# Order of the small VectorE work in an attention set-up, and which of it releases ScalarE's exponentials

### What is the reference?

```python
# N = 2500 nodes, 40000 edges, 256 features
def gat_conv(x, W, al, ar, b, src, dst):          # H = 8 heads, D = 32, run twice
    h = (x @ W).reshape(N, H, D)
    el = jnp.einsum('nhd,hd->nh', h, al)
    er = jnp.einsum('nhd,hd->nh', h, ar)
    e = jax.nn.leaky_relu(el[src] + er[dst], 0.2)
    m = jax.ops.segment_max(e, dst, num_segments=N)
    ex = jnp.exp(e - m[dst])
    s = jax.ops.segment_sum(ex, dst, num_segments=N)
    out = jax.ops.segment_sum((ex / s[dst])[:, :, None] * h[src], dst, num_segments=N)
    return jax.nn.elu(out.reshape(N, H * D) + b)
...
def _gat_head(x, src, dst, Wh, ah, n_nodes):      # 4 heads of 64, run once, at the end
    h = x @ Wh
    s = (h @ a1)[src] + (h @ a2)[dst]
    e = jnp.exp(-jax.nn.leaky_relu(s, 0.2))
    rowsum = jax.ops.segment_sum(e, src, num_segments=n_nodes)
    hp = jax.ops.segment_sum(e[:, None] * h[dst], src, num_segments=n_nodes) / rowsum[:, None]
    return jax.nn.elu(hp)
...
# between them: layer norms, a linear layer, three mean-aggregating layers and a decoder
```

### What was edited?

The products that make `cB` and `cN` go from ahead of the first reductions to behind the semaphore that releases the transpose. The subtraction that makes `XC` itself now releases ScalarE's exponentials `U` and `V`; a new semaphore `s_tt`, set by the last operations on `tt` and `tt2`, releases the two of `F12`. The operations on `kap` move up between the others, and the scaling of `U` and `V` waits for two exponentials instead of four. All operations stay the same in number, size and engine.

```diff
@@ vector engine
                         ch(v.tensor_scalar(th(XC), cv, float(sgn), None, ALU.mult))
-                        ch(v.tensor_scalar(th(cB), cv, BIG, None, ALU.mult))
-                        if not split:
-                            ch(v.tensor_scalar(th(cN), cv, -BIG, None, ALU.mult))
                         ch(v.tensor_reduce(top1[:, nh:nh + 1], hmax[:, :], AX.X, ALU.max))
                         ch.wait()
...
                         v.sem_inc(s_top, 1)
+                        ch(v.tensor_scalar(th(cB), cv, BIG, None, ALU.mult))
+                        if not split:
+                            ch(v.tensor_scalar(th(cN), cv, -BIG, None, ALU.mult))
                         v.wait_ge(s_turn, 1)
...
-                        ch(v.tensor_tensor(th(XC), th(XC), A, ALU.subtract))
+                        v.tensor_tensor(th(XC), th(XC), A, ALU.subtract).then_inc(s_e, 1)
+                        ch(v.tensor_scalar(kap[:, :], most[:, nh:nh + 1], 1.0, None, ALU.max))
                         ch(v.tensor_tensor(th(tt), rv, A, ALU.add if sgn > 0 else ALU.subtract))
-                        ch(v.tensor_scalar(kap[:, :], most[:, nh:nh + 1], 1.0, None, ALU.max))
                         ch.wait()
+                        ch(v.reciprocal(kap[:, :], kap[:, :]))
...
-                        ch(v.reciprocal(kap[:, :], kap[:, :]))
                         ch.wait()
+                        ch(v.tensor_scalar(kap[:, :], kap[:, :], TOP * LO, None, ALU.mult))
                         for q in (tt, tt2):
-                            ch(v.tensor_scalar(q[:, TH - nh:TH], q[:, TH - nh:TH], padneg[:, 0:1], None, ALU.add))
+                            v.tensor_scalar(q[:, TH - nh:TH], q[:, TH - nh:TH], padneg[:, 0:1], None, ALU.add).then_inc(s_tt, 1)
                         ch.wait()
-                        v.tensor_scalar(kap[:, :], kap[:, :], TOP * LO, None, ALU.mult).then_inc(s_e, 1)
-                        v.wait_ge(s_ex, 4)
+                        v.wait_ge(s_ex, 2)
                         ch(v.tensor_scalar(U, U, kap[:, 0:1], None, ALU.mult))
@@ scalar engine
                         a.wait_ge(s_e, 1)
                         a.activation(U, XC[:, :], ACT.Exp).then_inc(s_ex, 1)
                         a.activation(V, XC[:, :], ACT.Exp, scale=SLOPE).then_inc(s_ex, 1)
+                        a.wait_ge(s_tt, 2)
                         a.activation(F12[:, 0, :], tt[:, :], ACT.Exp).then_inc(s_ex, 1)
```

More of the change, by code:

```diff
@@ L878, in attention @@
                     psM, psB = ph.ps("psM", [nh + 1, P]), ph.ps("psB", [P, nh + 1])
-                    s_vp, s_v, s_top, s_turn, s_dg, s_all, s_e, s_ex, s_one, s_F, s_hi, s_lo = (
-                        ph.sem(n) for n in ("vp", "v", "top", "turn", "dg", "all", "e", "ex", "one", "F", "hi", "lo"))
+                    s_vp, s_v, s_top, s_turn, s_dg, s_all, s_e, s_tt, s_ex, s_one, s_F, s_hi, s_lo = (
+                        ph.sem(n) for n in ("vp", "v", "top", "turn", "dg", "all", "e", "tt", "ex", "one", "F", "hi", "lo"))
                     block = ph.enter_context(nc.Block())
```

### What did one profiled run look like?

How to read it: one execution, slowest core, us unless ns; L and a number is a source line. 1 busy time by engine, 2 the same in 40 slices (tenths; PEclk the granted TensorE clock), 3 DMA queues, 4 the chain that set the end, 5 groups by cost and what they waited for, 6 DMA issues and landing times. The chain is left out here.

```text
span 2083.8 us, 62466 instructions
## 1 busy us (share of the span) xinstructions
PE 1690.7 (81%) x21608; PEld 1337.5 (64%) x21608; DVE 1561.6 (75%) x3518; ACT 1345.5 (65%) x2207; POOL 279.2 (13%) x446
## 2 busy tenths in 40 slices
PE   3988873899989739998992799998989985688883
PEld 1222222888989528898891577775548973688883
DVE  6999988899999889999997522222333257899996
ACT  0257546999999569999994622221113365899986
POOL 2555510566600000000000000000000000000000
PEclk9999997999999969999996999999999997799997
DMA  2000000001100000100101200000010010000002
GB/s 74 17 2 2 2 1 27 28 28 41 40 29 28 1 30 28 41 32 35 40 16 55 94 2 0 0 0 8 0 36 24 20 59 14 14 21 22 21 22 101
DMA packets 34806, 54.83 MB, mean 26 GB/s; under 512 B 10708, under 2 KB 26256, under 8 KB 34448
## 3 DMA queue, kind: packets, MB, share of 16 engines
q1 hardware_dynamic: 30992, 51.59, 7.5%
q0 software_dynamic: 3584, 0.06, 0.1%
HBM read 43.14 MB, written 8.49 MB: 25 GB/s over the span
## 5 line engine op out<-in xcount | busy, mean ns | idle before, releaser
L1106 ACT ACTIVATE Rm<-rows,cB 128x1280 bf16<-128x1280 f32 (+3 forms) x816 | 847.2, 1132 | 32.5 <-DVE Mn L1141 19.3
L1243 PE MATMUL ps<-R,M 128*128 128x132 f16 (+1 forms) x8640 | 684.5, 221 | 117.3 <-DVE Mn L1141 62.8
L1243 PEld LDWEIGHTS ps<-R,M 128*128 128x128 f16 x8640 | 545.6, 97 | 141.4 <-DVE M L1151 51.7
L1151 DVE TENSOR_TENSOR M<-Rm,C 128x1280 f16<-128x1280 bf16 (+3 forms) x816 | 528.4, 674 | 37.2 <-ACT Rm L1106 27.0
L1236 PE MATMUL ps<-HB,C 128*128 128x66 f16 x6400 | 304.1, 194 | 60.5 <-DVEq L1132 60.5
L1236 PEld LDWEIGHTS ps<-HB,C 128*128 128x128 f16 x6400 | 258.9, 98 | 60.7 <-DVEq L1132 60.7
L642 PE MATMUL acc<-ohc,ohl 128*128 128x500 f16 x806 | 216.2, 380 | 42.3 <-DVE ohl L596 33.4
L1154 DVE SCALAR_TENSOR_TENSOR M<-rows,cN,C 128x1280 f16<-128x1280 f32 (+1 forms) x144 | 217.2, 1509 | 0.0
L593 DVE TENSOR_SCALAR ohc<-cells,near 128x1000 f16<-128x1000 f16 x403 | 196.5, 488 | 17.1 <-PE acc L642 10.5
L642 PEld LDWEIGHTS acc<-ohc,ohl 128*128 128x128 f16 x806 | 52.9, 97 | 198.1 <-DVE ohl L596 161.9
L431 POOL DMA_INDIRECT wd<-wv,wi x112 | 135.2, 1207 | 151.3 <-issue 106.9
(11 more groups left out here) (296 smaller groups left out, 2257.5 us busy)
## 6 DMA issues: line engine op xcount, KB each, us to landing
rows<-rowd SPq DMA_DIRECT2D x32, 640.0 KB, 3.9
rows<-rowd SPq DMA_DIRECT2D x16, 320.0 KB, 3.4
xd<-R SPq DMA_DIRECT2D x4, 640.0 KB, 2.9
xr<-xd SPq DMA_DIRECT2D x20, 128.0 KB, 2.0
xd<-HB SPq DMA_DIRECT2D x1, 2560.0 KB
xr<-xd SPq DMA_DIRECT2D x5, 512.0 KB, 7.0
R<-in_x SPq DMA_DIRECT2D x1, 2432.0 KB
xr<-in_x SPq DMA_DIRECT2D x19, 128.0 KB, 2.0
```

The source lines that it names most:

```text
L1106: a.activation(Rm[:, s % SG, 0:wide(p)], rows[:, p % 2, 0:wide(p)], ACT.Relu, bias=cB[:, ds(h + s * nh, 1)]).then_inc(s_R, 1)
L1151: v.tensor_tensor(M[:, u, 0:wide(p)], Rm[:, u, 0:wide(p)], Cs, ALU.min).then_inc(s_M if s in ONE else s_cut, 1)
L1243: m = pe.matmul(region(p % 2, r), lhsT, rhs, start=split and opens and r % 3 == 0, stop=True, skip_group_check=True)
```

### What were the times without the change?

| What | Value |
|---|---|
| time, median of 3 (lowest to highest) | 2088.42 us (2086.89 to 2089.89) |
| the profiled execution: time, span | 2085.56 us, 2083.8 us |
| busy share: TensorE, VectorE, ScalarE, GpSimd | 81%, 75%, 65%, 13% |
| mean granted TensorE clock | 0.943 |
| set-up, first call: first VectorE operation to first operation of the long stage | 332.84 to 366.55 us |

### Faster or slower?

New time over old: 0.9984, so close to no change.

| | before | after |
|---|---|---|
| time, median of 20 runs (lowest to highest) | 2088.30 us (2085.58 to 2089.89) | 2084.85 us (2082.70 to 2086.47) |
| ratio to before, 95% interval | | 0.9984 (0.9978 to 0.9990) |
| the profiled execution: time, span | 2085.56 us, 2083.8 us | 2084.67 us, 2082.8 us |
| set-up, first `XC` product to first operation of the long stage, calls 1, 2, 3 | 33.7, 33.7, 35.8 us | 32.0, 32.1, 34.9 us |

The kernel is faster by 3.45 us (0.16%); the interval reaches from 2.1 to 4.6 us. The two profiled executions differ by less, 1.0 us of span, because the one of before was a quick one, 2.7 us under its median.

The account below looks back on a forecast made before the run. The prediction took VectorE's chain of small waiting operations to bound the set-up, and VectorE the stretch behind it. Twice 1.65 and once 1.2 us, summed as about 4.4 us, gave 2084.0 us, range 2081.6 to 2086.6 us.

Parts of the forecast that it names:

- The sum: Gains of the set-ups in all three calls: twice 1.65 and once 1.2, given as about 4.4 us or 0.21%.
- The main cause: Scaling of `U` and `V`: its idle wait goes entirely, L965 hides; about 1.25 us per 8-head call, 1.0 in the third.
- The products behind the turn: Two products ahead of the reductions fit into VectorE's transpose wait; 0.35 to 0.4 us per 8-head call, 0.2 in the third.
- The carrying to the end: From set-up to long stage: each 0.1 us off the chain starts the long stage 0.1 us sooner.
- The way to the other side: Long stage raises its clock some us later in each call, taking all back: about 2090 us; no chance of its own.

### Why was the prediction right or wrong?

The forecast was 2084.0 us with a range of 2081.6 to 2086.6; 2084.85 us were measured, faster by 3.45 us where 4.4 were forecast. That is 0.16%: the outcome lies within 0.2%, which had a chance of 0.45, and just misses the gain of over 0.2%, which had 0.52. The sum itself was slightly off: twice 1.65 and once 1.2 us make 4.5 us, not 4.4.

**The main cause holds.** The gain comes from VectorE's idle time in front of the scaling of `U` and `V`, 1.08 us in an 8-head call and 0.81 us in the third, which waited for four exponentials that all started late. It is gone in the trace after. In the trace before, from the subtraction on (the scaling followed at 339.56 us), and the third call's subtraction:

```profile
336.54 0.33 DVE L944 TENSOR_TENSOR XC<-XC,most 128x160 f32<-128x160 f32 x1
...
338.51 0.34 ACT L994 ACTIVATE weights<-XC 128x160 f32<-128x160 f32 x1 [3.51 <-DVE kap L965]
338.75 0.33 ACT L995 ACTIVATE weights<-XC 128x160 f32<-128x160 f32 x1
338.98 0.32 ACT L996 ACTIVATE F<-tt 128x160 f32<-128x160 f32 x1
339.20 0.32 ACT L997 ACTIVATE F<-tt 128x160 f32<-128x160 f32 x1
...
1755.66 0.24 DVE L944 TENSOR_TENSOR XC<-XC,most 128x80 f32<-128x80 f32 x1
```

From the subtraction to the scaling, the first and third call's 3.02 and 2.79 us became 1.70 and 1.75, that is 1.32 and 1.04 us for forecasts of 1.25 and 1.0. Two steps share it: with the wait for four put back alone, the first call's stretch is 2.50 us. Taken in this order, the earlier start and the moved `kap` give 0.52 us, and then the wait for two instead of four 0.80 us. The shares depend on the order: by an estimate from the rows above, the shorter wait alone would have let the scaling start when `V` was done at 339.08 us and not the last exponential at 339.52 us, a gain of 0.44 us; that was not tried.

**The products behind the turn.** Forecast 0.35 to 0.4 us in an 8-head call, by hiding them in the wait for the transpose with hardly any delay; the first call's stretch from `XC` to the subtraction fell from 3.70 to 3.30 us. The sum fits, but in part by luck. The products did delay what follows: the reduction behind them started 0.17 us after the transpose's end (334.85 to 335.02 us), where it had started 0.03 us after it, so the move gave about 0.28 us up to that reduction. The rest of the 0.40 us is TensorE's product `psB`, 0.56 us long in the trace before and 0.45 in the trace after. The transpose and this product in the trace before:

```profile
334.74 0.28 PE L916 MATMUL psM<-ident,top 128*9 128x128 f32 x1 [1.50 <-DVEq L935]
...
335.73 0.56 PE L919 MATMUL psB<-dg,one 9*128 9x9 f32 x2 [0.72 <-DVE dg L939]
```

The product's length goes with the granted clock, which falls at about this point: 0.50 on the mean over the product before, 0.65 after. In the second call the product took 0.56 us at 0.50 in both traces, and the stretch went from 3.71 to 3.43 us, 0.28 us. For the third call 0.2 us was forecast and 0.09 us found (2.80 to 2.71 us, and the same 0.09 in a second pair of traces): the reduction that now comes right behind `XC` took 0.26 us there, where it had taken 0.15. So the term of the products was too large and that of the scaling slightly too small, and in the sum of the set-ups they offset each other.

**The carrying to the end.** The prediction's step was that each 0.1 us off the set-up's chain starts the long stage 0.1 us sooner, and that the sum over three calls is the gain in time. The first half was seen: the three set-ups, up to the long stage's first operation, are shorter by 1.71, 1.60 and 0.98 us, 4.3 us for the 4.4 of the sum. The second half is the step that came out too large as a sum of time: 3.45 us, with an interval of 2.1 to 4.6 us that still holds 4.3. A test with a known size, sixteen more products in each set-up, which made the three set-ups 14.6 us longer, cost 15.2 us (13.5 to 16.9), so no large share of what happens on this chain is lost on the way. In the two traces the first two calls' gain is carried almost whole: from the first long stage's start to the second call's first product 372.5 us passed before and 372.4 after, and from the second long stage's start to the first operation behind it 333.6 and 333.7 us. For the missing 0.9 us the traces name one candidate, the third long stage: four traces with the new release have it at 271.4 to 273.0 us, four without at 270.3 to 271.8. That would eat up the third call's 1 us, but the ranges overlap, and that the change causes it was not tried; what goes with its length is the granted clock (next paragraph). Kernels with only parts of the change had less gain in time than in their set-ups, too (1.8 us of time for 3.5 us with the products in their old place), at intervals of 1.6 us and more. That a small part is given back is thus likely but not shown.

**The way to the other side** was that the long stage, begun at another moment, gets its full clock some us later in each call and takes the gain back. In the first call the clock did rise later, with a mean of 0.50 in the second 4 us of the long stage against 0.69 before, and the stage did not get longer: VectorE and ScalarE were busy throughout those 4 us and got through as many operations (5 and 4) at either clock. In the third call VectorE got through 6 at a clock of 0.50 and 9 at 0.83, and there the stage does go with the clock. In six traces of both orders, where that stretch had a mean clock of 0.50, 0.50, 0.54, 0.58, 0.66 and 0.71, the stage took 273.0, 272.7, 271.8, 271.4, 270.6 and 270.3 us. Two traces of the new release, with 0.83 and 0.82, took 271.4 and 272.2 us, and had less clock afterwards (0.97 in the next 256 us, the others 0.98 to 0.99). So what this rival names is seen in the third call alone, and there the stage differs by 2.7 us between the extremes. It is read from eight traces, and no run set the clock. Nor does one moment belong to one kernel: two traces of the whole change had 0.83 and 0.50. The Trainium skill ("TensorE: Matmul & The Clock Gate", Part 1: The HAM clock gate) says that the moment at which the clock rises varies from run to run of one kernel. The trace agrees: two executions of one kernel had 0.58 and 0.66 in that stretch.

### What carries over to other kernels?

Where one wait gathers several results, look at which of them the next instruction reads: releasing the producer as soon as its own input was there, with the small operations moved into the gap, took 0.5 us off the chain here, and splitting the wait on top of that another 0.8 us. Work whose result is needed later largely fits into a wait for another engine: two products, started 0.2 us apart, went into a wait of 0.43 us and delayed what follows by about 0.14 us. A gain of 0.2% has to be read in the stage where it arises, since stages that nothing touched scatter by as much from one execution to the next (646.6 to 650.1 us for the same layers between the second and third call).

### What did the runs show of the hardware?

- Bounds on the reads of a table into registers were dear: with 150 such reads bounded, 50 on each of three engines, the counting stage took 273.6 us instead of 257.8, 0.3 us more for each of its 50 windows, and the kernel 13.8 and 15.9 us more in two samples. In the trace each bounded read is followed by register operations (0.17 to 0.22 us) and an assertion (0.02 us) that the other does not have.
- A VectorE operation that waits for nothing starts ahead of the end of the one before it, by 0.08 us (the subtraction began at 336.38 us and lasted 0.32 us, the next one began at 336.62). One that waits for its forerunner's semaphore starts 0.03 us behind its end (337.10 and 337.13 us). A wait inside such a chain thus costs about 0.1 us, and an independent small operation between two others took 0.07 us of the chain (the first operation on `kap` began at 336.62 us, the next one at 336.69). The Trainium skill ("VectorE: DVE Perf Modes", section "The DRAIN you can't avoid") reports eight copies for which a semaphore after each cost nothing extra. Here, too, a raised semaphore alone did not hold up the next operation (the subtraction raises one); the 0.1 us come with the wait for it.
